# GpSimd's products, the router's place on TensorE, a shorter decay chain and two output transfers in a four-stage sequence kernel on eight cores

**Profiler page.** How to read it: one execution, slowest core, us unless ns; L and a number is a source line. 1 busy time by engine, 2 the same in 40 slices (tenths; PEclk the granted TensorE clock), 3 DMA queues, 4 the chain that set the end, 5 groups by cost and what they waited for, 6 DMA issues and landing times.

```text
span 77.4 us, 1855 instructions; the slowest of 8 cores (76.6 to 77.4 us)
## 1 busy us (share of the span) xinstructions
PE 65.0 (84%) x715; PEld 45.3 (59%) x715; DVE 64.3 (83%) x157; ACT 47.0 (61%) x101; POOL 23.8 (31%) x36
## 2 busy tenths in 40 slices
PE   4997978898899999998999996769799999878030
PEld 1334635785478677667688473326696888766010
DVE  0079999899999999995999787977898989866970
ACT  3267369139998609998399907573753079569100
POOL 7330000700599960009991000000000861480000
PEclk9999999999999999999999999999999999999955
DMA  0729899999897100000385979920000000000001
GB/s 0 206 16 250 219 274 297 373 313 373 260 314 293 32 7 8 0 0 8 79 137 103 147 174 143 212 98 0 0 0 0 0 0 8 0 0 0 4 0 68
DMA packets 4442, 8.55 MB, mean 110 GB/s; under 512 B 818, under 2 KB 3538, under 8 KB 4178
## 3 DMA queue, kind: packets, MB, share of 16 engines
q1 hardware_dynamic: 4000, 8.30, 41.0%
q10 hardware_dynamic: 434, 0.14, 0.8%
HBM read 8.29 MB, written 0.16 MB: 109 GB/s over the span
## 4 chain that ended last, share of the span: by engine, by line
PE 57%; DVE 19%; ACT 12%; DMA 4%; issue 4%; DVEq 0%; ACTq 0%
PE bank L591 7%; PE bank L580 5%; DMA lead<-in_lead 4%; PE bank L853 4%; PE bank L629 3%; DVE fwd_even L988 3%; PE bank L882 3%; PE bank L864 3%; PE bank L758 3%; PE bank L705 2%; PE bank L783 2%; PE bank L661 2%; PE bank L847 2%; DVE bwd_even L986 2%; ACT q_heads L452 2%
## 5 line engine op out<-in xcount | busy, mean ns | idle before, releaser
L403 ACT ACT_TABLE_LOAD x6 | 7.7, 1283 | 1.3 <-PEq L1395 1.2
L459 ACT ACTIVATE probs<-bank 128x1024 f32<-128x1024 f32 x6 | 5.7, 1026 | 2.3 <-PE bank L591 2.3
L599 PE MATMUL bank<-still 128*128 128x512 bf16 x15 | 5.8, 555 | 1.1 <-POOL still L328 1.1
L376 POOL TENSOR_TENSOR eu<-eu,fown 128x256 f32<-128x256 f32 x1 | 0.7, 732 | 19.2 <-PE bank L882 19.2
L988 DVE TENSOR_TENSOR_SCAN fwd_even<-numbers,seq 128x256 f32<-128x256 f32 x8 | 5.8, 735 | 0.0
L580 PE MATMUL bank<-consts_bf 128*128 128x256 bf16 (+1 forms) x24 | 5.0, 312 | 0.5 <-ACT k_heads L452 0.5
L1258 DVE TENSOR_TENSOR probs<-bank,wmask 128x1024 f32<-128x1024 f32 x4 | 4.8, 1221 | 0.6 <-PE bank L882 0.6
L986 DVE TENSOR_TENSOR_SCAN bwd_odd<-seq,numbers 128x255 f32<-128x255 f32 (+1 forms) x8 | 5.2, 676 | 0.0
L986 DVE TENSOR_TENSOR_SCAN bwd_even<-seq,numbers 128x255 f32<-128x255 f32 x8 | 5.2, 664 | 0.0
L988 DVE TENSOR_TENSOR_SCAN fwd_odd<-numbers,seq 128x256 f32<-128x256 f32 (+1 forms) x8 | 5.1, 669 | 0.0
L1069 DVE TENSOR_REDUCE row_max<-bank 128x4 f32<-128x1024 f32 x4 | 4.8, 1218 | 0.0
(11 more groups left out here) (247 smaller groups left out, 182.8 us busy)
## 6 DMA issues: line engine op xcount, KB each, us to landing
switch<-in_switch SPq DMA_DIRECT2D x1, 2048.0 KB, 14.8
wmask<-decay_rows SPq DMA_DIRECT2D x1, 2048.0 KB, 15.8
weights<-in_weights SPq DMA_DIRECT2D x1, 1280.0 KB, 18.9
weights<-in_weights SPq DMA_DIRECT2D x1, 768.0 KB, 6.9
weights<-in_weights SPq DMA_DIRECT2D x1, 512.0 KB, 9.4
consts<-in_consts SPq DMA_DIRECT2D x1, 469.5 KB, 8.1
fk<-in_fside SPq DMA_DIRECT2D x1, 256.0 KB, 3.2
x<-in_x SPq DMA_DIRECT2D x1, 256.0 KB, 3.9
```

Of the source, the lines that this page charges most:

```text
L403: A.add_instruction(mybir.InstLoadActFuncSet(name=nc.get_next_instruction_name(), act_func_set_id=which))
L459: A.activation(probs[:, 2 * u + rp], pair(base + 2 * rp)[:].rearrange("p (b n) -> p b n", b=2), ACT.Exp, scale=D0 ** -0.5).then_inc(s["pro ...
L599: mm(bk(at), still[:, 0:P], still[:], start=True, stop=True)
```

**Old kernel.**

| | before |
|---|---|
| device time, median of 3 runs | 79.29 us (79.27 to 79.57) |
| device time of the profiled execution | 79.17 us |
| span of its slowest core (core 3) | 77.4 us |
| spans of all cores | 76.6 to 77.4 us |
| mean granted TensorE clock of core 3 | 0.977 of full speed |
| busy: PE, DVE, ACT, POOL | 65.0, 64.3, 47.0, 23.8 us |
| chain that ended last | PE 57%, DVE 19%, ACT 12%, DMA 4%, issue 4% |

**Computes.**

```python
def _bi_wkv(r, k, v, w, u, time_emb):          # the cond of every layer, with its own w and u
    tf = sigmoid(sum(time_emb, axis=-1))[:, None, None]
    decay = exp(-exp(w))[None, :] * (0.5 + 0.5 * tf[:, :, 0])
    ek = exp(minimum(k, 30.0)); ekv = ek * v
    nf, df = forward scan of (ekv, ek): a = a * decay + ekv_t
    nb, db = the same scan in reverse
    euk = exp(minimum(u + k, 30.0))
    num = nf + nb - ekv + euk * v
    den = df + db - ek + euk
    return sigmoid(r) * (num / maximum(den, 1e-08)) * (0.8 + 0.2 * tf)

x = x + _L0_attn_ref(_L0_cond_ref(x, fside, fside, ...), Wq, Wk, Wv, Wo)        # layer 0: causal softmax attention
x = x + _L0_ffn_ref(_L0_cond2_ref(x, fside, fside, ...), switch_w, switch_b, ...)  # layer 1: router, top 2 of 8 experts, w3
x = x + _L1_attn_ref(_L1_cond_ref(x, fside, fside, ...), ...)                   # layer 2: RWKV attention with group norm
x = x + _L1_ffn_ref(_L1_cond2_ref(x, fside, fside, ...), weight, ...)           # layer 3: FP8-quantised linear layer
```

**Patch.** GpSimd's two products of layer 1 wait for the last forward numerator scan of layer 2 instead of the scan after it, and its denominator product of layer 2 waits for `b2s`, the last of the router's gate values. On TensorE the six `second_num` products go behind the router's products, the two `third_residual` products go behind the experts' first and second products, and the turning of the row maxima (`turned_max(1)`) goes behind the first column scores instead of between their blocks. The decay factor is worked out in three operations of VectorE instead of four, two of which no longer wait for ScalarE's second exponential. The output leaves in two transfers, one for each channel block and on different queues, each as soon as its block is added.

```diff
--- before.py
+++ after.py
@@ -311,7 +311,7 @@
                          bass.AP(rows.tensor, 0, [[2, P], [4 * P, H1 // 2], [1, 2 * P]])).then_inc(s["wmask"], 16)
 
             sp.wait_ge(s["out_ready"], 1)
-            sp.dma_start(d["out"], out[:]).then_inc(s["out_left"], 16)
+            sp.dma_start(d["out"][:, 0], out[:, 0]).then_inc(s["out_left"], 16)
             sp.wait_ge(s["out_left"], 16)
 
         @block.gpsimd
@@ -365,6 +365,7 @@
             G.tensor_tensor(eu[:, 1, 1], f[:, 1], rec[:, 1], ALU.mult).then_inc(s["rec_used"], 1)
             pool.wait_ge(s["euk"], 3)
             G.tensor_tensor(eu[:, 2, 0], eu[:, 2, 1], fk[:], ALU.mult).then_inc(s["eukv"], 1)
+            pool.wait_ge(s["b2s"], 1)
             pool.wait_ge(s["rec"], 2)
             pool.wait_ge(s["eukv"], 2)
             G.tensor_tensor(eu[:, 2, 1], fwds[0][:, 1], rec[:, 2], ALU.mult).then_inc(s["rec_used"], 1)
@@ -416,7 +417,7 @@
             act.wait_ge(s["params"], 1)
             link(A.activation(dw, cw, ACT.Exp))
             act.wait_ge(s["params"], 2)
-            A.activation(tf, csum, ACT.Exp, scale=-1.0)
+            A.activation(tf, csum, ACT.Exp, scale=-1.0).then_inc(s["tf"], 1)
             A.activation(dw, dw, ACT.Exp, scale=-1.0).then_inc(s["decays"], 1)
             for k in range(NB):
                 act.wait_ge(s["clipped"], k + 1)
@@ -567,12 +568,15 @@
             for k in range(NB):
                 act.wait_ge(s["out1_full"], k + 1)
                 A.activation(sig[:, 3, k, 0:OWN], bk(OUT_BANK[k])[:, 0:OWN], ACT.Sigmoid).then_inc(s["sig"], 1)
+            act.wait_ge(s["out_ready"], NB)
+            act.dma_start(d["out"][:, 1], out[:, 1]).then_inc(s["odd_left"], 16)
+            act.wait_ge(s["odd_left"], 16)
 
         @block.tensor
         def _(pe):
             mm = nc.tensor.matmul
 
-            def scores(dst, kind, kb, base, left, right, masked_at, order, ready, amid=lambda: None):
+            def scores(dst, kind, kb, base, left, right, masked_at, order, ready):
 
                 n = 2 * P if kind == "wide" else P
                 for g in order:
@@ -582,8 +586,6 @@
                        start=True, stop=False)
                 blocks = [(kb, e) for e in range(2)] if kind == "wide" else [(c, e) for c in range(NB) for e in range(2)]
                 for b, (c, e) in enumerate(blocks):
-                    if b == 1:
-                        amid()
                     for part in range(n // P):
                         at = slice(part * P, part * P + P)
                         for g in range(RG):
@@ -645,14 +647,13 @@
                                                    mx[:, t, kb, 144 * e:144 * e + P], ident)
                 last.then_inc(s["mt_full"], 1)
 
-            def column_scores(u, order, ready, amid=lambda: None):
+            def column_scores(u, order, ready):
                 kind, kb, base = ST_UNITS[u]
                 keys = slice(0, P) if kind == "wide" else slice(P, T)
                 tokens = slice(0, T) if kind == "wide" else slice(P, T)
 
                 scores("st_full", kind, kb, base, lambda rows, e, c: ke[rows, e, c, keys],
-                       lambda rows, e, c: qe[rows, e, c, tokens], LATER_TURNED, order, ready,
-                       amid)
+                       lambda rows, e, c: qe[rows, e, c, tokens], LATER_TURNED, order, ready)
 
             def weighted_wide(n):
                 kb, rp = GROUPS[n]
@@ -729,7 +730,8 @@
                 if g == 0:
                     pe.wait_ge(s["max_in"], NB)
 
-            column_scores(0, (3, 1, 0, 2), turned_in, lambda: turned_max(1))
+            column_scores(0, (3, 1, 0, 2), turned_in)
+            turned_max(1)
             column_scores(1, (3, 2, 1, 0), turned_in_odd)
             column_scores(2, range(RG), lambda g: pe.wait_ge(s["probs"], g // 2 + 1))
 
@@ -767,13 +769,6 @@
                     last = mm(bk(4)[:, k * C + o * P:k * C + (o + 1) * P], mat("v1")[:, o, k * P:(k + 1) * P],
                               const("centre"), start=True, stop=True)
             last.then_inc(s["wv_full"], 1)
-            pe.wait_ge(s["probs"], 6)
-            pe.wait_ge(s["eukv"], 2)
-            second_num(0, 0)
-            pe.wait_ge(s["num_scans2"], 1)
-            second_num(0, 1)
-            second_num(1, 0)
-
             pe.wait_ge(s["in_switch"], 16)
             for k in range(NB):
                 pe.wait_ge(s["z1"], k + 1)
@@ -786,23 +781,26 @@
                                   tile_position=(0, 32 * j))
             last.then_inc(s["lg_full"], 1)
 
-            second_num(0, 2).then_inc(s["num_sum2"], 1)
-            second_num(1, 1)
-            pe.wait_ge(s["in_consts"], 16)
+            pe.wait_ge(s["probs"], 6)
+            pe.wait_ge(s["eukv"], 2)
+            second_num(0, 0)
+            pe.wait_ge(s["num_scans2"], 1)
+            second_num(0, 1)
             pe.wait_ge(s["lgr"], 1)
             mm(bk(1)[:, 0:E], const("ones"), lgr[:], start=True, stop=True).then_inc(s["logit_full"], 1)
-            second_num(1, 2).then_inc(s["num_sum2"], 1)
+            second_num(0, 2).then_inc(s["num_sum2"], 1)
+            second_num(1, 0)
+            second_num(1, 1)
 
             def third_residual(o):
                 pe.wait_ge(s["x1"], o + 1)
                 mm(bk(SUM_BANK[o])[:, 0:T], ident, x1[:, o], start=True, stop=False)
 
-            third_residual(0)
             pe.wait_ge(s["in_expert"], 16)
             pe.wait_ge(s["hot"], 1)
             mm(bk(1)[:, 64:64 + TOPK * EB], const("place"), hot[:].rearrange("p k c -> p (k c)"), start=True,
                stop=True).then_inc(s["chosen_full"], 1)
-            third_residual(1)
+            second_num(1, 2).then_inc(s["num_sum2"], 1)
 
             def turned(i, kb):
                 n = (i + kb) % RG
@@ -819,6 +817,7 @@
                         last = mm(bk((4, 0)[k] + kb)[to, 0:T], bd[at, 0, k], z1[at, kb], start=True, stop=True,
                                   tile_position=(at.start, to.start))
                 last.then_inc(s["h_full"], 1)
+            third_residual(0)
             pe.wait_ge(s["bd2"], 1)
             for k in range(TOPK):
                 pe.wait_ge(s["gel"], k + 1)
@@ -829,6 +828,7 @@
                                   stop=(k == TOPK - 1), tile_position=(to.start, at.start))
                     if k == TOPK - 1:
                         last.then_inc(s["e_full"], 1)
+            third_residual(1)
             for k in range(NB):
                 pe.wait_ge(s["ffn"], k + 1)
                 for o in range(NB):
@@ -955,7 +955,8 @@
                 for o in range(NB):
                     last = mm(bk(o)[:, 0:OWN], wbf[:, k, o * P:(o + 1) * P], qbf[:, k], start=(k == 0),
                               stop=(k == NB - 1))
-            last.then_inc(s["last_full"], 1)
+                    if k == NB - 1:
+                        last.then_inc(s["last_full"], 1)
 
         @block.vector
         def _(dve):
@@ -1001,17 +1002,17 @@
             for k in range(NB):
                 V.tensor_scalar(seq[:, 0, k], fk[:, k], 30.0, None, ALU.min).then_inc(s["clipped"], 1)
 
+            dve.wait_ge(s["tf"], 1)
+            link(V.tensor_scalar(tf, tf, 2.0, 2.0, ALU.mult, ALU.add))
+            link(V.reciprocal(dfac, tf))
             dve.wait_ge(s["decays"], 1)
-            link(V.tensor_scalar(tf, tf, 1.0, None, ALU.add))
-            link(V.reciprocal(csum, tf))
-            link(V.tensor_scalar(dfac, csum, 0.5, 0.5, ALU.mult, ALU.add))
-            link(V.tensor_scalar(dec, dw, dfac, None, ALU.mult))
+            link(V.scalar_tensor_tensor(dec, dfac.to_broadcast([P, 2 * LAYERS]), 0.5, dw, ALU.add, ALU.mult))
 
             dve.wait_ge(s["bwd_padded"], 1)
             dve.wait_ge(s["ek"], 1)
             scan(0, 1, False, 0).then_inc(s["fwd_den0"], 1)
             scan(0, 1, True, 0).then_inc(s["bwd_den0"], 1)
-            V.tensor_scalar(gain, csum, -0.2, -0.8, ALU.mult, ALU.add)
+            V.tensor_scalar(gain, dfac, -0.4, -0.8, ALU.mult, ALU.add)
             dve.wait_ge(s["ek"], NB)
             scan(0, 1, False, 1).then_inc(s["fwd_den0"], 1)
             scan(0, 1, True, 1).then_inc(s["bwd_den0"], 1)
@@ -1109,9 +1110,9 @@
             dve.wait_ge(s["euk"], 3)
             link(V.tensor_tensor(fwds[0][:, 1], fwds[0][:, 1], eu[:, 2, 1], ALU.add))
             V.tensor_scalar(fwds[0][:, 1], fwds[0][:, 1], 1e-8, None, ALU.max).then_inc(s["den_max2"], 1)
-            scans(2, 0, False)
+            scans(2, 0, False).then_inc(s["front_scans"], 1)
             dve.wait_ge(s["own_padded"], 1)
-            scan(3, 0, False, 0).then_inc(s["front_scans"], 1)
+            scan(3, 0, False, 0)
             for n in (1, 3):
                 dve.wait_ge(s["av_full"], n + 1)
                 V.tensor_copy(zaug[:, n], bk(n)[:, 0:T]).then_inc(s["zaug_odd"], 1)
@@ -1318,10 +1319,10 @@
             for k in range(NB):
                 V.tensor_copy(x3[:, k], bk(OUT_BANK[k])[:, 0:OWN]).then_inc(s["x3"], 1)
             dve.wait_ge(s["x3"], NB)
```

(8 more changed lines are left out.)

**Estimate beforehand.** TensorE was taken to bound the kernel where the change acts most. Gains of 1.3, 0.3 and 0.15 us against costs of 0.3 and 0.2 us summed to -1.25 us: 78.05 us, range 77.5 to 78.8 us.

**Effect.** New time over old: 0.9846, so faster.

| | before | after |
|---|---|---|
| device time, median (range) | 79.43 us (79.27 to 80.24, 4 runs) | 78.06 us (77.55 to 78.44, 4 runs) |
| ratio, 95% interval | | 0.9846 (0.9812 to 0.9879) |
| device time of the profiled execution | 79.17 us | 77.55 us |
| span of its slowest core | 77.4 us (core 3) | 75.8 us (core 5) |
| busy PE, DVE, ACT, POOL | 65.0, 64.3, 47.0, 23.8 us | 64.5, 63.5, 47.2, 24.1 us |

The change makes the kernel 1.5% faster. The work is nearly the same; what moved is its order. Part of the difference between the two series lies outside the cores: two of the first four runs took 2.4 and 2.6 us more than their slowest core's span, where most other runs took 1.8 us more.

The account below looks back on a forecast made before the run.

Parts of the forecast that it names:

- The router's gain: At the router: three numerator products (1.30 us) leave TensorE's chain for VectorE's routing time, if z1 is as early; -1.3 us.
- The quotients freed by at least 0.7 us: Layer 1's two quotients (2.31 us), freed of GpSimd's layer-2 product, and the backward scans end at least 0.7 us earlier.
- z1 then limited by ScalarE's gate: Before the router: z1 then waits for ScalarE's gates, complete at 40.98 us; the router can start near 41.45 us.
- The start: At the start one VectorE step of 0.17 us and the wait for ScalarE's second exponential leave the chain; -0.3 us.
- The turning of the row maxima: Turned after the column scores, VectorE's 0.66 us addition into the queries partly stands bare before the second scores; +0.3 us.
- GpSimd's moved product beside the scan between the experts and their sum: GpSimd's moved product of 1.26 us falls on a scan between the experts and their sum; +0.2 us.
- The end: At the end the first block is added one product earlier and half of 0.35 us overlaps; -0.15 us.
- The way to a slower kernel: GpSimd gets ahead of the next scan, holding VectorE about 1.26 us before the attention output's copy; 79.7 us, slower 0.06.

**Why the prediction was right, and where its terms were off.**

The main cause of the gain is the router's start, and its full size took two parts of the change together. Before, three numerator products of 1.30 us in all, which only layer 2 needs, stood ahead of the router in TensorE's program. In the changed kernel the router's first product starts 1.32 us sooner when the shift that it inherits from earlier stages is taken off. With TensorE's order alone put back, z1 (the gated quotient that feeds the router) stayed as early, and the router lost 1.29 us and the span of the slowest core 1.3 us.

- **The router's gain, forecast as 1.3 us: right in size and in mechanism.** The moved products were to fit into TensorE's waits while VectorE works out the routing. They do: from the router's mask (the first VectorE step on its products) to the experts' weights the distance to the kernel before stays at 1.50 us.
- **The quotients freed by at least 0.7 us: right, and more.** The two quotients of layer 1 took 2.31 us while GpSimd multiplied beside them and 0.98 us after, and the backward scans behind them ended 1.52 us sooner (at 39.89 instead of 41.41 us), of which 0.2 us is inherited. With both of GpSimd's waits put back the quotients took 2.33 us and the router's mask came 0.56 us later. So TensorE's order alone, without the early z1, keeps about 0.75 us of the 1.3 us, and the early z1 alone nothing. The two engines take turns: with only GpSimd's wait for the gates taken out, its product ran from 38.30 to 39.56 us at its usual 1.26 us and the quotient beside it grew from 412 to 1484 ns. The Trainium skill, "SBUF — State Buffer", section "SBUF: two separate sides", says why: a GpSimd operation that reads SBUF and a VectorE operation with two SBUF inputs contend for one port pair, and the first to start holds it for its whole length. The trace agrees: every quotient that was held ended 0.27 to 0.29 us after the GpSimd product beside it, and a numerator product of VectorE beside GpSimd's late one, with one input in PSUM, kept its length (two took 0.75 us before and after). The prediction named two causes, that product gone and GpSimd's others sooner. The first freed 1.07 us of the second quotient (1484 to 412 ns); the second freed 0.25 us of the first quotient (897 to 647 ns), which the GpSimd product ahead had held and still holds in part.
- **z1 then limited by ScalarE's gate: right.** VectorE sat idle for 0.65 us before z1, behind a table load of 1.28 us and a sigmoid of 0.40 us. Close behind lies the next limit: the router started 0.64 us behind z1's first operation, straight off TensorE's own products, where it started 0.60 us behind it in the two kernels in which TensorE waited for z1 (both of GpSimd's waits put back, and only the one for the gates taken out). So an earlier z1 alone would have gained nothing more, and TensorE's own products ending sooner only 0.04 us. With GpSimd's waits put back z1 came 0.61 us later behind the first scan, and the mask 0.56 us. The profile's chain names VectorE's three scans between z1 and the mask (1.85 us, up to 43.19 us), but the router's products end at the same time, and the mask began 1.99 to 2.00 us behind the router's start in every trace, also with TensorE's order put back, where the scans were done 1.3 us before it. So shorter scans alone would not have helped.
- **The start, forecast as -0.3 us: measured -0.35 us,** from VectorE's first operation to the first scan (1.75 us before, 1.40 us after, and 1.40 or 1.41 us in every other trace with the shorter decay chain). No run had this part alone put back.
- **The turning of the row maxima (a transposition on TensorE), forecast as +0.3 us: measured +0.29 us,** and with the turning alone put back between the score blocks the mask came 0.28 us sooner, the slowest span fell from 75.8 to 75.5 us and the kernel took 77.37 us, 0.9785 of the time before (0.9768 to 0.9801). This part of the change is a loss.
- **GpSimd's moved product beside the scan between the experts and their sum, forecast as +0.2 us: measured +0.12 us.** The scan grew from 0.68 to 1.32 us, but before there had been 0.44 us of idle time behind it, which took most of that.
- **The end, forecast as -0.15 us: borne out by the traces, not resolved in device time.** From the last products to the span's end the six traces with two transfers show 3.1 to 3.35 us and the two with one transfer 3.4 to 3.5 us, with spans known to 0.1 us; with the output alone put back into one transfer the kernel took 77.67 us, beside 77.59 us.
- **The way to a slower kernel did not happen.** GpSimd, released one scan sooner, was to get in ahead of VectorE's next scan. That scan kept its 0.67 us, and GpSimd's first product took 1.58 us instead of 1.27 us: VectorE had started first. So of the 0.6 us of earlier release GpSimd's chain kept about 0.3 us.

That the forecast of 78.05 us met the recorded median of 78.06 us is luck. Its terms add up to -1.25 us; by the traces the slowest span fell by 1.6 us, of which 0.12 us is a sooner arrival of the first input and about 1.5 us the change. Two of the four runs of the changed kernel had 0.6 to 0.8 us more outside the span than usual, which raised the median; the same kernel measured again took 77.59 us. The missing 0.2 us is spread over the terms: about 0.05 us each at the start and the end, 0.08 us at the scan between the experts and their sum, and 0.03 us at the router and the turning together.

**What to carry to other kernels.**

Before moving work on the engine that bounds a stage, find what that engine will wait for next: here the router's place was worth 1.3 us only because GpSimd's products were taken from beside VectorE's quotients at the same time; TensorE's part alone keeps about 0.75 us of that and GpSimd's part alone nothing. Work that nobody needs soon belongs into a wait that the profile shows, and the wait must have room for it also in the new timing. A transpose that feeds another engine can be worth placing in the middle of independent products, even if that delays their consumer: the changed kernel gave 0.28 us away by putting it at their end.

**What was not expected of the hardware.**

VectorE's operations with two inputs in SBUF and GpSimd's products excluded each other in both directions: GpSimd's product of 1.27 us took 1.58 us when a scan had started just before it, and a scan of 0.68 us took 1.32 us, and a quotient of 0.41 us took 1.48 us, when GpSimd had started first. Because of that, GpSimd's start one scan sooner brought only part of that scan's length.

The device time is not always the slowest span plus a constant. The excess was 1.75 to 1.85 us in most runs of all kernels, but 2.2 to 2.9 us in some: in one of nine runs of the kernel before in either series, in two of four of the changed kernel and in none of six later ones, in three of four runs with TensorE's order put back and in three of six with GpSimd's waits put back. The spans of these runs were usual. For differences of half a microsecond the spans of the cores are the safer measure; where the excess comes from stays open.
